# Four query products move into the expert stage; the query stage begins with rotations

**Profile.** The page is one execution under the profiler, slowest core; times in us unless marked ns, Lnnn a source line. Parts: engine busy times, 40 slices in busy tenths (PEclk is TensorE's granted clock), DMA queues, the critical chain, the costliest instruction groups (busy, mean ns, idle before and its releaser), DMA issues. The chain is left out here.

```text
span 1523.4 us, 25175 instructions
## 1 busy us (share of the span) xinstructions
PE 1422.3 (93%) x8344; PEld 1071.1 (70%) x8344; DVE 1146.7 (75%) x1570; ACT 614.4 (40%) x1082; POOL 743.4 (49%) x666
## 2 busy tenths in 40 slices
PE   4799999999999999999999988999989989988998
PEld 3578877877887788788778766777756645445557
DVE  4798897898888988988988876455767666666652
ACT  4344434433443433444434322454442224555551
POOL 3166667567666766666685572322746100222240
PEclk8899999999999999999999998999989989999999
DMA  5234232333333323333323116798455544564222
GB/s 188 84 98 120 90 130 92 97 104 107 86 116 117 103 78 115 111 109 96 117 90 102 65 42 227 271 411 304 138 182 196 170 134 128 155 156 138 80 89 84
DMA packets 89844, 202.79 MB, mean 133 GB/s; under 512 B 13752, under 2 KB 15416, under 8 KB 89512
## 3 DMA queue, kind: packets, MB, share of 16 engines
q1 hardware_dynamic: 86008, 189.50, 39.0%
q0 software_dynamic: 3760, 12.32, 2.5%
HBM read 169.29 MB, written 36.19 MB: 135 GB/s over the span
## 5 line engine op out<-in xcount | busy, mean ns | idle before, releaser
L929 DVE SCALAR_TENSOR_TENSOR ss_cv<-ss_pp,ss_cpar,ss_cv 128x511 f32<-128x511 f32 (+2 forms) x288 | 214.5, 747 | 28.1 <-ACT ss_cv L779 20.7
L949 DVE TENSOR_TENSOR_SCAN ss_Lm<-ss_daz,ss_id 128x1024 f32<-128x1024 f32 x64 | 196.7, 3074 | 0.4
L72 PE MATMUL ss_pp<-xT,wx 128*128 128x512 f32 x384 | 160.0, 417 | 13.2 <-PEq L61 8.9
L73 PE MATMUL ss_pp<-xT,wx 128*128 128x512 f32 x384 | 151.5, 395 | 0.0
L74 PE MATMUL ss_pp<-xT,wx 128*128 128x512 f32 x384 | 151.0, 393 | 0.0
L2584 ACT ACTIVATE fi_PT<-fi_p 128x512 f32<-128x512 f32 x160 | 89.9, 596 | 108.0 <-PE fi_p L2402 108.0
L1097 POOL TENSOR_TENSOR ss_CD<-ss_din,ss_Cc 128x1024 f32<-128x1024 f32 x48 | 119.9, 2499 | 21.6 <-ACT ss_Cc L799 21.6
L1124 POOL TENSOR_TENSOR ss_rstd<-ss_var,ss_half 128x1 f32<-128x1 f32 x64 | 67.4, 1053 | 117.6 <-DVE ss_var L1008 117.1
L1111 POOL TENSOR_TENSOR ss_z<-ss_zf,ss_z 128x512 fp32r<-128x512 f32 x64 | 102.5, 1601 | 28.4 <-ACT ss_z L845 28.3
L72 PE MATMUL ss_pt<-ss_wo,ss_z 128*128 128x512 f32 x256 | 107.7, 421 | 2.3 <-POOL ss_z L1111 2.3
L779 ACT ACTIVATE ss_cv<-ss_pp,ss_cpar 128x512 f32<-128x512 f32 x96 | 74.0, 771 | 87.1 <-PE ss_pp L74 87.1
(11 more groups left out here) (387 smaller groups left out, 3586.5 us busy)
## 6 DMA issues: line engine op xcount, KB each, us to landing
ss_daz<-daz_dram SPq DMA_DIRECT2D x64, 512.0 KB, 3.8
ss_stage<-w_pieces SPq DMA_DIRECT2D x102, 256.0 KB
ss_din<-din_dram SPq DMA_DIRECT2D x48, 512.0 KB, 5.4
mo_raw_gu<-w_gu SPq DMA_DIRECT2D x34, 512.0 KB, 5.6
mo_raw_dn<-w_dn SPq DMA_DIRECT2D x35, 256.0 KB, 7.4
y_dram<-x SPq DMA_DIRECT2D x31, 256.0 KB, 6.5
QK<-q_stack SPq DMA_DIRECT2D x32, 192.0 KB, 4.3
QK<-k_stack SPq DMA_DIRECT2D x32, 192.0 KB, 5.7
```

Of the source, the lines that this page charges most:

```text
L72: pe.matmul(out, lhs[0], rhs[0], start=start, stop=False)
L73: pe.matmul(out, lhs[0], rhs[1], start=False, stop=False)
L929: dve.scalar_tensor_tensor(cv[:, m % 2, i:], pp[:, m % 2, :L - i], cpar[:, m, KC - 1 - i:KC - i], cv[:, m % 2, i:], ALU.mult, ALU.add).the ...
L949: dve.tensor_tensor_scan(Lm[:, j % 2, :], daz[:, j % 2, :], id8[:].rearrange("p h t -> p (h t)"), 0.0, ALU.mult, ALU.add).then_inc(scan, 1)
```

**Old kernel.**

| | us |
|---|---|
| median of 3 runs (lowest, highest) | 1528.06 (1521.36, 1530.63) |
| the profiled execution | 1525.58 |
| its span | 1523.4 |

**Computes.**

```python
# end of layer 0: s is the mixer's output; the experts' output is gated in
g = silu(ffn0(xn))            # 16 routed experts, 2 per token, and a shared one
x = x + s * g
xn = layernorm(x)             # 1024 tokens x 512
# start of layer 1: attention of 32 heads of 16
q, k, v = (proj(w) for w in (wq, wk, wv))   # each 512 x 512
q = q * cos + rotate_half(q) * sin
k = k * cos + rotate_half(k) * sin
```

**Patch.** Three things are done.

- The two PSUM tensors that held the expert stage's gate and up halves now live on into the query stage, as its four product banks. After the transposes of tiles 0 to 4, TensorE makes the query products of batch 0 in the expert stage, two before the transpose of tile 5, one before that of tile 6 and one last. Each waits for the low parts of tiles 0 to 3 and for the add that frees its bank.
- The query stage begins by evicting and rotating these four. Its items are in another order (all query items, then all key items); the products of items 4 to 15 follow, into four banks. The key and value weights are split in quarters between items.
- The rotation tables are loaded in the expert stage. The value and router weights are loaded after item 1 is stored, and the stores of `x1` follow items 4 to 11, one each. The lists of VectorE, ScalarE and GpSimd in the expert stage's end are put in another order, and `down_shared(0)`, `(1)` and `(7)` and some transposes change places.

```diff
+            def first_queries(m):
+                pe.wait_ge(lo_d, HB)
+                pe.wait_ge(f_d, m + 3)
+                for k in range(KD):
+                    matmul3(pe, first_bank[m], both(wq, slice(None), k, slice(m * P, (m + 1) * P)),
+                            both(xT, slice(None), k, slice(0, L)), k == 0, k == KD - 1)
...
             gate_half(7)
-            down_shared(0)
-            down_shared(1)
             up_half(7)
-            for i in range(2, 6):
+            for i in range(0, 6):
                 down_shared(i)
             turn_x1(0)
             down_shared(6)
             turn_x1(1)
-            turn_x1(2)
             down_shared(7)
-            for i in range(3, 8):
+            for i in range(2, 5):
                 turn_x1(i)
+            first_queries(0)
+            first_queries(1)
+            turn_x1(5)
+            first_queries(2)
+            turn_x1(6)
+            turn_x1(7)
+            first_queries(3)
...
-        items = [(b, i, m) for b in range(NB) for i in range(2) for m in range(KD)]
-        N = len(items)
+        items = [(b, i, m) for i in range(2) for b in range(NB) for m in range(KD)]
+        N, DONE = len(items), KD
+        bank = [pq[:, 0, :], pl[:, 0, :], pq[:, 1, :], pl[:, 1, :]]
...
+                if n == 1:
+                    sp.dma_start(stage[:, 1].rearrange("p k n -> p (k n)"), w_v).then_inc(ld[1], 16)
+                    sp.dma_start(wr_in[:].rearrange("p k n -> p (k n)"), w_r).then_inc(ld_r, 16)
+                if DONE <= n < DONE + TT:
+                    t = n - DONE
+                    sp.dma_start(x1_dram[t * P:(t + 1) * P, :], x1[:, t, :]).then_inc(x_kept, 16)
...
             for n, (b, i, m) in enumerate(items):
+                if n < DONE:
+                    if n < 2:
+                        rotate(n)
+                    continue
                 if i == 1 and b == 0:
-                    pe.wait_ge(wl_d[0], 1)
-                if n >= 2:
-                    pe.wait_ge(raw_d, n - 1)
+                    pe.wait_ge(wl_d[0], m + 1)
+                pe.wait_ge(raw_d, n - 3)
                 for k in range(KD):
-                    last = matmul3(pe, pq[:, n % 2, :], ...
+                    last = matmul3(pe, bank[n % 4], ...
                 last.then_inc(proj, 1)
-                if n:
-                    rotate(n - 1)
+                for j in {4: (2,), 5: (3,), 6: (4, 5), 7: (6,)}.get(n, (n - 1,)):
+                    rotate(j)
```

More of the change, by code:

```diff
@@ L1158, in _, with moe_phase @@
             steps(pool, step)
-def moe_phase(nc, w_gu, w_dn, route_par, xn_dram, y_dram, route_dram, xT, ident, f_acc, s_acc, x_dram, w_q, wq, wq_at):
+def moe_phase(nc, w_gu, w_dn, route_par, xn_dram, y_dram, route_dram, xT, ident, f_acc, s_acc, x_dram, w_q, wq, wq_at, pg, pu, constants):
     with ExitStack() as ctx:
@@ L1221, in moe_phase @@
         NG = len(yg)
-        pg = ctx.enter_context(nc.psum_tensor("mo_pg", [P, 2, 512], F32))
-        pu = ctx.enter_context(nc.psum_tensor("mo_pu", [P, 2, 512], F32))
         pd = ctx.enter_context(nc.psum_tensor("mo_pd", [P, 2, 512], F32))
@@ L1243, in moe_phase @@
         NSB = len(sum_bank)
+        first_bank = [pg[:, 0, :], pu[:, 0, :], pg[:, 1, :], pu[:, 1, :]]
+        ldc = sem("ldc")
+        assert nc.sbuf_base <= 229344 - 4 * (P + 2 * L) - 1088
         block = ctx.enter_context(nc.Block())
@@ L1290, in _ @@
                     keep(t - NW + 1)
+            for dst, src in constants:
+                sp.dma_start(dst[:], src).then_inc(ldc, 16)
             for t in range(NT - NW + 1, NT):
@@ L1301, in _ @@
                 sp.dma_start(xr[:, i, :], x_dram[i * P:(i + 1) * P, :]).then_inc(ldx[i], 16)
+            sp.wait_ge(ldc, 48)
         @block.tensor
@@ L1547, in _ @@
             high_shared(5)
+            first_row(0)
             high_shared(6)
-            first_row(0)
             first_row(1)
@@ L1553, in _ @@
             weigh_x1(0)
-            weigh_x1(1)
+            high_shared(7)
             first_row(3)
-            high_shared(7)
-            weigh_x1(2)
             first_row(4)
+            for i in range(1, 4):
+                weigh_x1(i)
             first_row(5)
-            weigh_x1(3)
+            normalise(0)
             weigh_x1(4)
-            normalise(0)
+            high_x1(0)
+            normalise(1)
             first_row(6)
-            high_x1(0)
             weigh_x1(5)
-            normalise(1)
+            normalise(2)
             high_x1(1)
-            normalise(2)
-            first_row(7)
-            weigh_x1(6)
             normalise(3)
@@ L1573, in _ @@
             high_x1(3)
+            normalise(4)
+            weigh_x1(6)
+            first_row(7)
+            normalise(5)
+            high_x1(4)
             weigh_x1(7)
-            normalise(4)
-            high_x1(4)
-            normalise(5)
+            high_x1(5)
             normalise(6)
-            high_x1(5)
             normalise(7)
@@ L1629, in _ @@
             pool.wait_ge(half_d, 1)
-            for i in range(0, 12):
+            for i in range(0, 13):
                 fetch(i)
             residual(0)
-            residual(1)
-            fetch(12)
             fetch(13)
             root(0)
+            residual(1)
             fetch(14)
             residual(2)
+            root(1)
             residual(3)
-            fetch(15)
-            root(1)
             root(2)
             residual(4)
+            fetch(15)
             root(3)
+            root(4)
             residual(5)
-            root(4)
             root(5)
@@ L1845, in _ @@
             product_shared(6)
+            both_rows(0)
             low_shared(6)
-            both_rows(0)
             both_rows(1)
+            product_shared(7)
             add(0)
             both_rows(2)
+            weighed(0)
+            low_shared(7)
+            both_rows(3)
             add(1)
-            weighed(0)
+            statistics(0)
             weighed(1)
[L1854 to L1857, removed]
             add(2)
-            statistics(1)
+            both_rows(4)
+            shifted(0)
             weighed(2)
             add(3)
-            both_rows(4)
-            both_rows(5)
-            shifted(0)
+            statistics(1)
             weighed(3)
@@ L1868, in _ @@
             weighed(4)
-            statistics(3)
+            both_rows(5)
+            shifted(1)
+            shifted(2)
             add(5)
             low_x1(0)
-            shifted(1)
+            statistics(3)
             both_rows(6)
+            statistics(4)
+            shifted(3)
+            low_x1(1)
+            add(6)
             weighed(5)
[L1875 to L1879, removed]
+            shifted(4)
+            low_x1(2)
+            low_x1(3)
             statistics(5)
             weighed(6)
-            shifted(4)
+            shifted(5)
             both_rows(7)
-            low_x1(2)
             add(7)
@@ L1887, in _ @@
             weighed(7)
-            shifted(5)
             residual_last()
             shifted(6)
-            low_x1(3)
             statistics(7)
@@ L1909, in load_unit, with qkv_phase @@
             sp.dma_start(QK[P // 2 * o:P // 2 * o + KB, w % SB, x].bitcast(F32), rows[:, h:h + HU - 1:2, :]).then_inc(done, 16)
-def qkv_phase(nc, x1, x1_dram, wq, w_k, w_v, rot_dram, cos_dram, sin_dram, w_r, xT, ident, V1, q_stack, k_stack, g_dram, QK, w_ab, wa, mask_dram, identb, maskb):
+def qkv_phase(nc, x1, x1_dram, wq, w_k, w_v, rot, cos, sin, w_r, xT, ident, V1, q_stack, k_stack, g_dram, QK, w_ab, wa, mask_dram, identb, maskb, pq, pl, top):
     with ExitStack() as ctx:
@@ L1922, in qkv_phase @@
         w = [wq] + [[sb(f"{n}{i}", [P, KD, DM], F32R) for i in range(2)] for n in ("wk", "wv")]
-        rot = sb("rot", [P, P])
-        cos = sb("cos", [P, L])
-        sin = sb("sin", [P, L])
         raw = sb("raw", [P, 2, L])
@@ L1941, in qkv_phase @@
         gT = sb("gT", [NA, T])
-        pq = ctx.enter_context(nc.psum_tensor("qk_pq", [P, 2, 512], F32))
         pr = ctx.enter_context(nc.psum_tensor("qk_pr", [P, 2, 512], F32))
-        pl = ctx.enter_context(nc.psum_tensor("qk_pl", [P, 2, 512], F32))
         ld_r, chain, rh_d, rl_d, lp, lT_d, tr, lg_d, gates_d, ex_d, sh_d, gt, gT_d, g_st = (sem(n) for n in (
@@ L1947, in qkv_phase @@
         ld = [sem(f"ld{i}") for i in range(2)]
-        ldc, proj, rotd, raw_d, t1_d, t2_d, qr_d, p1_d, p2_d, vp, v_d, vz = (sem(n) for n in (
-            "ldc", "proj", "rotd", "raw_d", "t1_d", "t2_d", "qr_d", "p1_d", "p2_d", "vp", "v_d", "vz"))
+        proj, rotd, raw_d, t1_d, t2_d, qr_d, p1_d, p2_d, vp, v_d, vz = (sem(n) for n in (
+            "proj", "rotd", "raw_d", "t1_d", "t2_d", "qr_d", "p1_d", "p2_d", "vp", "v_d", "vz"))
         ld_a, ah_d, al_d = [sem("ld_a0"), sem("ld_a1")], sem("ah_d"), sem("al_d")
@@ L1953, in qkv_phase @@
         wh_d, wl_d = sem("wh_d"), [sem(f"wl_d{i}") for i in range(2)]
+        assert nc.sbuf_base <= top
```

(79 more changed lines are left out.)

**Forecast.** TensorE was taken to set the query stage's pace: 32.9 + 14.2 + 0.8 + 1.5 = 49.4 us, 15 less; minus 3.5 in the expert stage, a net gain of 11.5, giving 1516.5 us, between 1509 and 1524.

**Outcome.** New time over old: 0.9974, so close to no change.

The changed kernel takes 1522.07 us (median of 15 runs, 1518.62 to 1525.71), the kernel before 1526.6 (15 runs, 1520.47 to 1530.63): ratio 0.9974, 95% interval 0.9964 to 0.9985. It is 4.5 us faster, and 11.5 had been forecast. The profiled execution took 1525.71 us, the slowest of the 15, so the two spans (1523.4 and 1523.8) don't show the gain; stretches of the traces do. What moves it was not looked into.

What follows compares the result with a forecast made beforehand.

Steps and rivals of the forecast that it cites:

- That four products hide in the expert stage's end: Expert stage's end: four products, 11 us, fill TensorE's waits from near 1107, and the stage ends some 3.5 us later.
- That the items would then lose only about 1.5 us in small waits: Query stage: 47.1 us of products and rotations, 0.8 for the first eviction, about 1.5 for small waits: 49.4 us.
- That the moved loads and stores do not lie on the path: Query stage: moved loads and stores cost nothing, as the store queue has two items' time.
- That the kernel before lost its 6.2 us in the items mostly to the clock at the stage's start: Query stage before: items took 64.33 us, sixteen pairs make 58.1, most of the rest is the lowered clock at its start.

**Why the prediction was right in its sign and wrong in its size.**

**That four products hide in the expert stage's end: right.** The four query products were forecast to take 11 us out of the query stage, and the expert stage to get about 3.5 us longer with them. With the products put back alone the kernel took 1533.06 us against 1527.68 for the kernel before beside it, ratio 1.0039, where the changed kernel has 0.9974: the products are worth 9.9 us. They start at 1105.30, 0.3 us behind the fourth low part, which had been forecast near 1107, and cost that stage 0.91 us; the rest of the change costs it 1.2 more (55.35 us before, 56.56 with the products back), together 2.1.

**That the items would then lose only about 1.5 us in small waits: wrong, and this is the step that failed.** The query stage's items were put at 49.4 us and took 57.52. The term of 1.5 us for waits had no source, and was below the 3.3 us that the rotations of the kernel before already waited. The main cause of the shortfall is GpSimd's fill of V1, 6.94 us, which the change keeps in the item loop, moves from item 8 to item 12 and puts behind a weight quarter (the low part of a quarter of the next weights, 1.74 us). The cos product behind it comes late, and over VectorE's sum, ScalarE's split and ScalarE's eviction so does a rotation, for which TensorE waits 2.67 us and then 0.98, with the granted clock at 0.50 in the 6.2 us behind. With the fill behind the last item alone, the time was 1515.86 us, ratio 0.9922 to the changed kernel's 0.9974, about 8 us less. The traces show 5.9 of it: the way from item 13's rotation to the router fell from 10.57 us to 5.81 and the router's stretch from 7.02 to 5.92. The fill's move is one line of the change (`if n == 2 * KD` became `if n == 3 * KD`), and the prediction passed over it.

The place among the last items is not what costs. With the fill alone put back at item 8 the kernel stayed at 0.9969, and 4.74 us were lost there. In the kernel before, the same fill at item 8 cost 1.01. In all three traces 11.2 us pass from the fill's start to the rotation that it holds; but GpSimd came to it 0.62 us after a rotation began in the kernel before, and 2.5 to 2.6 us in the other two, with a quarter of 1.74 us just ahead. That the quarters make the fill so dear is read from these starts and not shown by an experiment: no run took the quarters out.

**That the moved loads and stores do not lie on the path: wrong for the loads.** With the load of the value weights put between two stores, ScalarE waited 3.52 us for the store behind it. With it back at the start, and the fill behind the last item, the kernel took 1513.99 us, ratio 0.9911, and the items 48.98 us. The loads' own share is seen in the traces: from item 4's rotation to item 6's it took 7.47 us, and 6.06 with the loads alone put first; with the fill behind the last item it took 8.23, and 5.48 with the loads put first too. The intervals of the times don't part this share from nothing. The stores of x1 were never put back alone, so their price is not shown; with them in their new place the items still took 48.98 us.

**That the kernel before lost its 6.2 us in the items mostly to the clock at the stage's start: wrong.** The two products ahead of its first rotation took 7.93 us (1118.92 to 1126.85, granted clock 0.68) where two at the full clock take 5.48, so the clock cost about 2.45. Its rotations waited 0.88, 0.99, 0.78 and 0.64 us, 3.3 in all. These could be read before the change, and showed that the rotations already ran with little to spare. For the new stage the sum had no term for a low clock at all.

**The account.** The items took 8.5 us less with the fill behind the last item and the loads at the stage's start than in the changed kernel (48.98 and 57.52): 4.76 at the fill, 1.99 around the rotations of items 5 and 6, and 1.65 at the stage's start, where the granted clock was 1.00 in that trace and 0.73 in the changed kernel's. The gain that was forecast, 11.5 us, is near what this kernel shows (0.9911 is 13.6 us of 1526.6). That it is so near is in part luck, as the full clock at the stage's start was no term of the forecast.

**Open.** What decides on a low clock at the stage's start, and on another in the value products (29.9 us in four of the seven traces, 28.3 in three), is not known; it makes up to 1.65 us in a trace at each place. At the stage's start the granted clock was 0.72 to 0.73 in the three traces that start with rotations and keep the fill in the loop, and 1.00 in the two with the fill behind the last item. The fill comes 27 us later or more, so nothing here links the two, but two traces can't tell it from chance, and part of the 8 us may be this clock. The wait ahead of item 5's rotation was 1.29 to 1.35 us in those three traces, 0.72 and 0.73 in the two, and 0.62 with the products put back; it wasn't traced further.

**What to carry to other kernels.**

When work is taken off the engine that sets the pace, read first what else in that loop had little to spare, here four waits of 0.6 to 1.0 us in the kernel before, and price every long instruction of the other engines by the distance from its start to the next matmul that it holds: 11.2 us here for a fill of 6.94. A long fill that is only needed later belongs behind the loop and not in it: here that one line was worth about 8 us, and the whole change 4.5. A wait of the matrix engine can cost its clock on top: behind a wait of 2.82 us the next pair of items took 1.77 us more, while behind one of 2.59 the granted clock stayed at 1.00.

**What the hardware showed that was not expected.**

In the changed kernel's trace an add or subtraction of two SBUF tiles on VectorE (128x512) takes 0.68 us while GpSimd fills V1 (at 1162.66 and 1164.93), but 1.00 to 1.78 us when GpSimd multiplies or subtracts SBUF tiles beside it (1.68 at 1170.41). VectorE's product with a PSUM operand took 0.68 us at 1160.95, beside GpSimd's subtraction of 1160.45 to 1162.19. The Trainium skill, "SBUF — State Buffer", section "Who interferes with whom", says that a VectorE instruction with two SBUF inputs contends with a GpSimd instruction that reads SBUF, not with one that only writes it, and that one with at most one SBUF input, outside the 2-port perf modes, does not; these rows agree.

Behind TensorE's wait of 2.67 us the granted clock was at 0.50 (1173.3 to 1179.5), that is the lower of its two levels, 1.2 GHz, and at 0.53 (1158.3 to 1161.5) behind the wait of 2.82 with the fill back at item 8. Not every such wait cost the clock: behind 2.59 us with the fill behind the last item (1140.8 to 1144.6) and behind 2.19 with the four products back in the query stage (1151.56 to 1155.29) it stayed at 1.00, and behind 0.78 and 0.99 us in the kernel before the next rotation kept its 1.02 us. The Trainium skill, "TensorE: Matmul & The Clock Gate", section "What's actually happening", says that the throttled state is the default and that activity releases it; the changed kernel's trace agrees, with the rotations at 2.08 and 2.07 us in place of 1.02 right behind the wait.
